# A two-layer graph network on one core: the feed-forward part taken block by block in place of two blocks at a time

### What does this kernel compute?

```python
def _L1_gnn_ref(x, edge_index, edge_type, self_W, self_b, rel_W, rel_b, ln1_w, ln1_b, W1, b1, W2, b2, ln2_w, ln2_b):
    h_all = jnp.einsum('nd,rdf->nrf', x, rel_W) + rel_b
    msg = h_all[src, edge_type]
    agg = jax.ops.segment_sum(msg, dst, num_segments=n)
    ...
    agg = agg / jnp.maximum(deg, 1.0)[:, None]
    h = x @ self_W + self_b + agg
    x1 = layer_norm(x + h, ln1_w, ln1_b)
    f = jax.nn.gelu(x1 @ W1 + b1, approximate=False) @ W2 + b2
    out = layer_norm(x1 + f, ln2_w, ln2_b)
    return out
...
h = jnp.maximum(_layernorm(x, axis=-1), 0.0)
x = x + _L0_gnn_ref(h, L0_gnn_wc, L0_gnn_wn, L0_gnn_bias, edge_index)
h = jnp.maximum(_layernorm(x, axis=-1), 0.0)
x = x + _L1_gnn_ref(h, ...)
```

### Which lines change?

Groups of two blocks become groups of one. Each block's first products are issued two per step over four steps (before: one per step over eight steps, on 250 columns for two blocks). The second products stay at two per step. The lags of ScalarE and VectorE behind TensorE, the two PSUM banks and the two gelu buffers stay, and the tiles for one group are half as wide.

```diff
-    GROUPS = [[0, 1], [2, 3], [4, 5], [6, 7], [8], [9]]
+    GROUPS = [[j] for j in range(NB)]
     BASE = [DONE[g[-1]] for g in GROUPS]
     GROUP_OF = {j: (g, a) for g, slots in enumerate(GROUPS) for a, j in enumerate(slots)}
 
     def w1_at(step):
-        return [(g, f) for g in range(len(GROUPS)) for f in range(KF) if BASE[g] + HALF + f == step]
+        return [(g, f) for g in range(len(GROUPS)) for f in range(KF) if BASE[g] + HALF + f // 2 == step]
 
     def w2_at(step):
         return [(j, f) for g, slots in enumerate(GROUPS) for a, j in enumerate(slots) for f in range(KF)
-                if BASE[g] + HALF + KF + 2 + (a * (KF + 2) + f) // 2 == step]
+                if BASE[g] + HALF + KF // 2 + 2 + f // 2 == step]
...
-                                    [("GP", [P, 2, 2, KF, 2 * BR], fp16), ("gl", [P, 2, 2 * BR], fp32)])
+                                    [("GP", [P, 2, 2, KF, BR], fp16), ("gl", [P, 2, BR], fp32)])
...
-                                 [("xT", [P, 2, 2, KD, 2 * BR], fp16)])
+                                 [("xT", [P, 2, 2, KD, BR], fp16)])
```

### What does the profiler show before the change?

The page is one execution under the profiler, slowest core; times in us unless marked ns, Lnnn a source line. Parts: engine busy times, 40 slices in busy tenths (PEclk is TensorE's granted clock), DMA queues, the critical chain, the costliest instruction groups (busy, mean ns, idle before and its releaser), DMA issues.

```text
span 752.8 us, 10102 instructions
## 1 busy us (share of the span) xinstructions
PE 602.0 (80%) x3290; PEld 388.2 (52%) x3290; DVE 536.5 (71%) x976; ACT 263.1 (35%) x542; POOL 443.2 (59%) x421
## 2 busy tenths in 40 slices
PE   0269879968999998899999957467869877868984
PEld 0135545635655665565666633234636645636753
DVE  8999989997766876776877433664746855858674
ACT  4787563201564555334442211112301301302332
POOL 0220006887777876676763047887877878778511
PEclk9999998978999999999999975857998998989999
DMA  8323364765597567656662457775666566666201
GB/s 213 105 74 122 110 210 124 259 197 159 154 317 246 157 200 279 193 170 195 188 194 80 138 169 222 228 214 148 181 183 169 170 182 188 179 176 185 76 17 40
DMA packets 52097, 128.21 MB, mean 170 GB/s; under 512 B 11807, under 2 KB 12182, under 8 KB 52046
## 3 DMA queue, kind: packets, MB, share of 16 engines
q0 software_dynamic: 29440, 87.08, 39.2%
q1 hardware_dynamic: 22606, 40.49, 16.7%
HBM read 121.59 MB, written 15.36 MB: 182 GB/s over the span
## 4 chain that ended last, share of the span: by engine, by line
PE 39%; DVE 22%; ACT 11%; POOL 11%; issue 9%; DMA 7%; DVEq 1%; POOLq 0%; ACTq 0%
PE mm L1162 20%; PE pair L1162 12%; POOL rows L422 10%; PE perm_ps L1162 6%; DMA rows<-message_table,gidx 6%; ACT paid L456 6%; DVE ACC L834 3%; DVE msg_out L1058 2%; DVE tileh L786 2%; ACT raw L448 2%; DVE stats L844 1%; POOL norms_sb L389 1%; DVE seen L686 1%; DVE place L714 1%; DVE plain L781 1%
## 5 line engine op out<-in xcount | busy, mean ns | idle before, releaser
L422 POOL DMA_INDIRECT rows<-beta_table,gidx x184 | 208.2, 1132 | 145.7 <-DVEq L799 73.9
L1162 PE MATMUL pair<-rows,onehot 128*125 128x512 f16 x736 | 228.6, 425 | 57.9 <-DMA rows<-message_table,gidx 38.6
L422 POOL DMA_INDIRECT rows<-message_table,gidx x184 | 203.2, 1105 | 76.8 <-issue 41.4
L834 DVE TENSOR_TENSOR ACC<-ACC,pair 125x513 f32 x184 | 126.4, 687 | 93.5 <-PE pair L1162 81.8
L1162 PEld LDWEIGHTS pair<-rows,onehot 128*125 128x125 f16 x736 | 88.3, 149 | 109.1 <-issue 44.6
L1162 PE MATMUL mm<-REL_W,h1T 128*125 128x512 f16 x480 | 118.8, 386 | 9.2 <-DVE h1T L1050 5.4
L456 ACT ACTIVATE paid<-tileh,pay 125x184 f16<-125x184 f16 x240 | 85.5, 435 | 97.9 <-DVE tileh L786 97.7
L1162 PE MATMUL perm_ps<-paid,plain 125*128 125x368 f16 x340 | 68.7, 351 | 29.0 <-DVE paid L791 17.0
L1162 PEld LDWEIGHTS mm<-REL_W,h1T 128*125 128x125 f16 x480 | 61.1, 138 | 44.1 <-DVE h1T L1050 5.9
L1162 PEld LDWEIGHTS pair<-ones,onehot 128*125 128x125 f16 x368 | 55.1, 150 | 35.5 <-issue 10.6
L1162 PE MATMUL mm<-xT,W_P 128*128 128x250 f16 (+1 forms) x576 | 61.5, 257 | 13.6 <-ACT gl L635 9.3
(11 more groups left out here) (193 smaller groups left out, 688.1 us busy)
## 6 DMA issues: line engine op xcount, KB each, us to landing
message_table<-msg_out SPq DMA_DIRECT2D x40, 224.0 KB
raw<-in_L_gnn_rel_W_dram SPq DMA_DIRECT2D x8, 1024.0 KB, 6.0
raw<-in_L_gnn_W_dram SPq DMA_DIRECT2D x8, 1024.0 KB, 6.5
rows<-beta_table,gidx POOLq DMA_INDIRECT x184, 3.9
rows<-message_table,gidx POOLq DMA_INDIRECT x184, 3.8
XA<-in_x_dram SPq DMA_DIRECT2D x2, 1120.0 KB
beta_table<-beta_out SPq DMA_DIRECT2D x10, 224.0 KB
out_dram<-ob SPq DMA_DIRECT2D x10, 224.0 KB
```

The costliest lines, as they stand in the source:

```text
L422: nc.gpsimd.indirect_dma_start(rows[:, n % RING, :], None, tables[l], bass.IndirectOffsetOnAxis(gidx[:, l, t:t + 1], 0), bounds_check=limi ...
L834: V.tensor_tensor(a, a, pair[n % 2][0:BR, 0:D + 1].unsqueeze(1), ALU.add).then_inc(added, 1)
L1162: return nc.tensor.matmul(*a, **k)
```

### How fast was the old version?

| | before |
|---|---|
| median of three runs | 755.24 us (755.06 to 759.99) |
| profiled execution | 754.62 us, span 752.8 us |
| TensorE matmul busy | 602.0 us (80%) |
| VectorE busy | 536.5 us (71%) |
| ScalarE busy | 263.1 us (35%) |
| GpSimd busy | 443.2 us (59%) |
| granted TensorE clock, mean | 0.925 |

### What was predicted before the run?

Gathers set the second layer's pace, but two serial steps per block take 13 us where gathers need 5.2; quiet steps win back about 3. About 29 us per block against 25, 32 us over eight, less a few: 784 us, range 765 to 803.

### What happened to the run time?

The edit cost 5.4% of the run time.

The changed kernel takes 797.76 us (median of 10 runs, 796.08 to 800.6) against 756.63 us for the kernel before (10 runs); the ratio is 1.0541, with a 95% interval of 1.052 to 1.0561. The profiled execution has a span of 795.1 us against 752.8 us.

What follows compares the result with a forecast made beforehand.

Steps and rivals of the forecast that it cites:

- The gathers set the pace, and TensorE mostly keeps up: Second layer: two gathers per step, some 2.6 us; TensorE needs 0.93 us for edge sums, 1.46 us per first product.
- The steps in series: Third product pair of a block: sums, add, low part, gelu, products in series, about 4.4 us, 8.5 us with the norm.
- The norm in the middle of one of them: VectorE's norm of the next block stands in one serial step per block, nearly 4 us up to the low part.
- The narrower products, 1.4 us per two blocks: First products on TensorE: 16 x 0.82 us against 8 x 1.46 us, adding 1.4 us per two blocks.
- 29 us per block against 25, 32 us over eight blocks, less a few for slack: Second layer: about 29 us per block against 25, 32 us over eight blocks, less a few for slack at the start.
- The quiet steps: Steps outside the serial ones win back 3 us or so, as the ring of rows holds five steps.
- A tail that hardly changes: End of the kernel: the tail was expected to hardly change.
- the case for the other side: Ring hides the serial steps, gathers keep pace, tail 4 us shorter: 751 us; faster by over 1% had chance 0.05.

### Why was the prediction right, and which terms were off?

The main cause is the one that was forecast: with two first products per step on two gelu buffers, a step's products wait for the low parts that VectorE makes only after adding that same step's edge sums, and in one step per block the next block's norm stands in front of them. TensorE's waits on gelu rose from 9.3 to 73.4 us, GpSimd's waits for TensorE to free row buffers from 12.4 to 54.6 us, and the kernel from 756.6 to 797.8 us, a ratio of 1.0541 (1.052 to 1.0561). With four gelu buffers in place of two and nothing else altered, the changed kernel took 747.5 us, and the two waits fell to 28.3 and 14.5 us. 784 us had been forecast, with a range of 765 to 803; the loss came out at 41 us where 29 had been forecast.

- **The gathers set the pace, and TensorE mostly keeps up.** Right for the kernel before, though two gathers of 1.1 us with 0.3 us of issue each are 2.8 us and not the 2.6 us a step that was written; the trace has 2.84. After the change the gathers were as long as before (1.09 us each), but they waited for TensorE.
- **The steps in series.** Right in kind. They were put at 8.5 and 4.4 us, and the trace has 9.97 and 5.13 us for them in the block whose third step begins at 563.8 us. With four gelu buffers the loss was gone, so no other part of the change is needed to explain it.
- **The norm in the middle of one of them.** It was counted as nearly 4 us, took 3.6 us there (566.7 to 570.3 us), and it is what makes the stall too long to hide. With the low parts moved ahead of the norm in VectorE's list, buffers and pace unchanged, the kernel took 760.1 us: the longer wait of a block fell from about 6.4 to about 3 us, and the last gather ended only 4.4 us later than in the kernel before. Part of an earlier block's second norm stood in the same step and held the add up for another 1.1 us; that had not been counted.
- **The narrower products, 1.4 us per two blocks.** This term did not reach the end. With blocks alone but one product per step, as many and as narrow products took 759.5 us, a ratio of 1.0017 (0.9998 to 1.0037): TensorE had the time to spare. With wide products for two blocks and two per step, the kernel took 794.4 us. The pace makes the loss at either width.
- **29 us per block against 25, 32 us over eight blocks, less a few for slack.** Too little, and this is the term that was mis-sized. Its own parts, 25 and 13 less 5.2 and 3, make 29.8 us, and 30.5 with the narrower products. The trace has 31.3 us per block in place of 26.0 (an eighth of the time from the end of step 15 to the end of step 88), and from step 15 to step 91 the loss is 47.8 us. What was left out is the clock: after the long wait TensorE's granted clock was 0.52 of full speed, close to 1.2 GHz in place of 2.4, so that the 24 matmuls of a step's two products took 2.49 us in place of 1.34 and the sums behind them 1.97 us in place of 1.09. That is some 2.0 us in that block, and an estimate of 16 us over eight blocks; no run held the clock up to show the share by itself. The quiet steps, on the other side, won back more than the 3 us that were put down for them, about 4 us a block: the two serial steps took 15.1 us, 9.4 more than two steps took before the change, and the whole block only 5.3 more. The Trainium skill (TensorE: Matmul & The Clock Gate, Part 1) says that the engine's clock stands at 1.2 GHz when it is idle or cold and at 2.4 GHz once it is busy; the two durations of these 24 matmuls, 1.34 and 2.49 us, agree.
- **A tail that hardly changes.** It became shorter by 5.9 us (35.0 in place of 40.9 us from the last sums to the end); the case for the other side had counted 4 us for it. Less work is left for it: 84 matmuls of second products and 156 of first products ran behind the last sums before, 48 and 120 after. Block 8's second products are now through before block 9's first ones start, so these run as one train, while before the two were interleaved. Either half of the change by itself left the end at 41.5 us: blocks alone with one product per step (60 and 156 matmuls), and two blocks to a group with two per step (66 and 120). What of the 5.9 us is the order and what the smaller rest of work, no run isolated. That the shorter end took back part of a loss that had been put too low is luck: it brought the total nearer than its terms.

### What carries over to other kernels?

When more work is put into one step of a software pipeline, count the buffers in steps and not in pieces: two buffers were two steps of slack at one product per step, and one at two. Then follow each engine's in-order list from the release of the buffer back to the step that makes it; if that leads into the same step, the step runs in series, and anything long that stands there, here a norm, is added to it. The wait of the engine that sets the pace (GpSimd on TensorE, 12 us before and 55 after) tells more of the time than the larger waits behind it. About 41 us of TensorE's waits on gelu put off the last step's sums by 40.5 us (752.4 against 711.9 us) where two blocks shared a group at two products per step: they came in bursts longer than the ring of row buffers holds, and GpSimd waited 45.7 us. The same 41 us put the sums off by 13.9 us (725.8) where the low parts had been moved ahead of the norm: they were short and spread, and GpSimd waited 20.8 us.

### What did the runs show of the hardware?

How long TensorE waits does not by itself tell the clock that follows. With the low parts ahead of the norm, a wait of 2.64 us was followed by the 24 matmuls of two products at the full clock (1.62 us, granted clock 1.00) and one of 2.65 us in the next block by the same matmuls at half (2.70 us, granted clock 0.50); the prediction had allowed for no loss of clock at all.
